# Closing the first experts inside the second attention: two batches in front, the others three batches ahead

### Which function is being tuned?

```python
x = x + tanh(g_xattn[0]) * L0_xattn(layernorm(x), ctx)
x = x + tanh(g_ffn[0]) * L0_ffn(layernorm(x))        # two expert rows per token, weighted by its gates
x = x + tanh(g_xattn[1]) * L1_xattn(layernorm(x), ctx)  # 16 heads of depth 16: softmax(q k / 4) v
x = x + tanh(g_ffn[1]) * L1_ffn(layernorm(x))
return x
```

### Which lines change?

The closing stage keeps batches 0 and 1. Batch 2 is closed in the attention's prologue. Batch n+3 is closed during the attention's batch n: its sums at steps 0 and 1, its statistics at step 3, its root at step 4, its normalisation at step 6 and its turning (a new side job XC) at step 9; the rows of the batch after it are gathered at step 5. The queries of the next pair move from steps 1 and 3 to steps 12 and 14. In the prologue keys come ahead of queries, and among the transfers of a pair the stacked queries come behind the stacked keys. The weight splits and fills of the closing stage are put in another order.

```diff
@@ -286,6 +286,9 @@
 HALF = (slice(0, P // 2), slice(P // 2, P))
 
 
+CLOSED_FIRST, CLOSE_AHEAD = 2, 3
+
+
 class Job:
 
 
@@ -329,8 +332,10 @@
 
     after, nxt, prev, older = batch + 2, batch + 1, batch - 1, batch - 2
     jobs = []
-    if not odd and h in (1, 3):
-        jobs.append(("Q", after, (h // 2, None)))
+    if not odd and h in (12, 14):
+        jobs.append(("Q", after, (h // 2 - 6, None)))
+    if h == 9:
+        jobs.append(("XC", batch + CLOSE_AHEAD, ()))
     if h in (2, 4):
         jobs.append(("K", after, (h // 2 - 1,)))
     if h == 5:
@@ -1158,14 +1163,16 @@
             walk(dve, part)
 
 
-def attention1(nc, t, dram, inputs):
+def attention1(nc, t, dram, closing, inputs):
 
     dv, n = DK1, "a1_"
-    prologue = [("Q", 0, (c, None)) for c in range(DC)] + [("K", 0, (c,)) for c in range(DC)]
+    prologue = [("K", 0, (c,)) for c in range(DC)] + [("Q", 0, (c, None)) for c in range(DC)]
     prologue += [("V", 0, (k,)) for k in range(KT)] + [("K", 1, (c,)) for c in range(DC)]
+    prologue += [("XC", b, ()) for b in range(CLOSED_FIRST, CLOSE_AHEAD)]
     SCORE_BANKS, BANKS, AHEAD = 3, 2, 8
     TURN_AFTER, VALUES_AFTER = 3, 4
-    plan = Plan(side_jobs1, prologue, ("K", "Q", "V", "XT"), ("K", "Q", "RB", "OP", "XT"), BANKS, 2)
+    plan = Plan(side_jobs1, prologue, ("K", "Q", "V", "XT", "XC"), ("K", "Q", "RB", "OP", "XT", "XC"),
+                BANKS, 2)
 
     with ExitStack() as ctx:
         def sb(name, shape, dt=F32):
@@ -1338,10 +1345,10 @@
                 if name == "prologue":
                     load_context(1)
                     stack_masks(0, 0)
+                    store_keys(name, 0, 0)
                     store_queries(name, 0, 0, 0)
-                    store_keys(name, 0, 0)
+                    stack_keys(0, 0)
                     stack_queries(0, 0)
-                    stack_keys(0, 0)
                     load_context(2)
                     store_keys(name, 0, 1)
                     stack_queries(0, 1)
@@ -1356,9 +1363,9 @@
                     load_context(2 * pair + 3)
                     store_keys(name, pair, 2)
                     store_queries(name, pair, 0, pair + 1)
-                    stack_queries(pair + 1, 0)
                     stack_masks(pair, 2)
                     stack_keys(pair, 2)
+                    stack_queries(pair + 1, 0)
                     load_context(2 * pair + 4)
                     store_keys(name, pair, 3)
 
@@ -1387,6 +1394,9 @@
                                          [w[:, d, :] for w in wv], d == 0, d == DC - 1)
                 elif j.kind == "Q":
                     c = j.args[0]
+                    if j.pair >= 0:
+                        turned_in = plan.latest(name, pair, j, "XC")
+                        pe.wait_ge(job_dve, plan.count(turned_in, "dve"))
                     for d in range(DC):
                         ins = three_pass(pe, bank[:, 0:2 * S], [w[:, d, c * P:(c + 1) * P] for w in wq],
                                          [x[:, d, xcols(b, 2 * S)] for x in t.xT], d == 0, d == DC - 1)
@@ -1406,6 +1416,11 @@
                     for c in range(DC):
                         ins = pe.transpose(bank[:, c * S:(c + 1) * S], t.xn[:, c * P:(c + 1) * P],
                                            t.ident[0:S, 0:S])
+                elif j.kind == "XC":
+                    pe.wait_ge(closing.xn_done, b + 1)
+                    for c in range(DC):
+                        ins = pe.transpose(bank[:, c * S:(c + 1) * S], closing.xn[b % 2][:, c * P:(c + 1) * P],
+                                           t.ident[0:S, 0:S])
                 ins.then_inc(job_done, 1)
 
             def scores_of(name, pair, local, h):
@@ -1486,11 +1501,17 @@
 
             def part(name, pair):
                 if name == "prologue":
+                    for b in range(CLOSED_FIRST, CLOSE_AHEAD):
+                        closing.root(pool, b)
                     split_low(1, 1)
                     split_low(2, 0)
                     return
                 for local, h in steps(name):
-                    p = back_of(name, pair, local, 1)
+                    p, new = back_of(name, pair, local, 1), 2 * pair + local + CLOSE_AHEAD
+                    if h == 4 and new < B:
+                        closing.root(pool, new)
+                    if h == 5 and new + 1 < B:
+                        closing.gather(pool, new + 1)
                     if h == 3 and p is not None:
                         spread_inverse(p)
                     if h == 9 and p is not None:
@@ -1546,7 +1567,7 @@
                     (k,) = j.args
                     ins = act.copy(V[j.batch % 2][:, k, :, 0:dv],
                                    bank[0:KR, 0:D].rearrange("k (h v) -> k h v", v=dv))
-                elif j.kind == "XT":
+                elif j.kind in ("XT", "XC"):
                     ins = act.copy(t.xT[0][:, :, xcols(b)], bank[:, 0:DC * S].rearrange("p (c s) -> p c s", s=S))
                 ins.then_inc(job_act, 1)
 
@@ -1636,10 +1657,17 @@
             def part(name, pair):
                 if name == "prologue":
                     for j in plan.of(name, pair):
+                        if j.kind == "V" and j.args == (0,):
+                            for b in range(CLOSED_FIRST, CLOSE_AHEAD):
+                                closing.add_half(dve, b)
+                                closing.add_rest(dve, b)
+                                closing.new_stats(dve, b)
+                        if j.kind == "XC":
+                            closing.norm(dve, j.batch)
                         read(name, pair, j)
                     return
                 for n_step, (local, h) in enumerate(steps(name)):
-                    p = back_of(name, pair, local, 1)
+                    p, new = back_of(name, pair, local, 1), 2 * pair + local + CLOSE_AHEAD
                     if name != "tail":
                         maximum(name, pair, local, h)
                     back = lagged(name, local, h, TURN_AFTER)
@@ -1647,6 +1675,15 @@
                         copy_turned(pair, *back)
                     for j in plan.of(name, pair, steps(name)[n_step - 1]) if n_step else ():
                         read(name, pair, j)
+                    if new < B:
+                        if h == 0:
+                            closing.add_half(dve, new)
+                        if h == 1:
+                            closing.add_rest(dve, new)
+                        if h == 3:
+                            closing.new_stats(dve, new)
+                        if h == 6:
+                            closing.norm(dve, new)
                     if p is not None:
                         if h == 2:
                             dve.wait_ge(exped, H * (p + 1))
@@ -2171,14 +2208,20 @@
             pool.indirect_dma_start(self.y[k][c][:], None, self.dram["moe_y"],
                                     bass.IndirectOffsetOnAxis(self.t.y_slots[:, i, c:c + 1], 0)).then_inc(self.y_in[k], 16)
 
-    def add_to_x(self, dve, i):
+    def add_half(self, dve, i):
         t, k = self.t, i % self.DEPTH
         dve.wait_ge(self.y_in[k], 32 * (i // self.DEPTH + 1))
         dve.scalar_tensor_tensor(out=t.x[:, i, :], in0=self.y[k][0][:], scalar=t.gates[:, i, 0:1], in1=t.x[:, i, :],
                                  op0=ALU.mult, op1=ALU.add).then_inc(self.half_added, 1)
+
+    def add_rest(self, dve, i):
+        t, k = self.t, i % self.DEPTH
         dve.wait_ge(self.half_added, i + 1)
         dve.scalar_tensor_tensor(out=t.x[:, i, :], in0=self.y[k][1][:], scalar=t.gates[:, i, 1:2], in1=t.x[:, i, :],
                                  op0=ALU.mult, op1=ALU.add).then_inc(self.x_done, 1)
+
+    def new_stats(self, dve, i):
+        t = self.t
         dve.wait_ge(self.x_done, i + 1)
         dve.bn_stats(self.stats[i % 2][:], t.x[:, i, :]).then_inc(self.stats_done, 1)
         dve.wait_ge(self.stats_done, i + 1)
@@ -2196,7 +2239,6 @@
 
     def norm(self, dve, i):
         dve.wait_ge(self.root_done, i + 1)
-        wait(dve, self.x_turned, i - 1)
         dve.tensor_scalar(self.xn[i % 2][:], self.t.x[:, i, :], self.mv[i % 4][:, 0:1],
                           self.rstd[:, i % 4:i % 4 + 1], ALU.subtract, ALU.mult).then_inc(self.xn_done, 1)
 
@@ -2239,7 +2281,6 @@
         one_row = ctx.enter_context(nc.sbuf_tensor("c_one_row", [P, 2], F32))
         inputs.stage(ctx)
         block = ctx.enter_context(nc.Block())
-        LOW_LAG = 3
 
         @block.sync
         def _(sp):
@@ -2254,22 +2295,25 @@
 
         @block.tensor
         def _(pe):
-            for b in range(B):
+            closing.turn_x(pe, 0)
+            inputs.bv_through_wo(pe)
+            for b in range(1, CLOSED_FIRST):
                 closing.turn_x(pe, b)
-            inputs.bv_through_wo(pe)
 
         @block.vector
         def _(dve):
-            for b in range(B + LOW_LAG):
-                if b < B:
-                    closing.add_to_x(dve, b)
-                if 1 <= b <= B:
```

(36 more changed lines are left out.)

### What does the profiler show before the change?

One profiled execution on the slowest core, in us unless ns is written; L12 is line 12 of the kernel. 1 busy time (PEld: TensorE's weight loads), 2 busy tenths in 40 slices (PEclk: granted clock), 3 DMA queues, 4 the chain that ended last, 5 costly groups with the idle time before them and its releaser, 6 DMA issues. The chain is left out here.

```text
span 1680.4 us, 33926 instructions
## 1 busy us (share of the span) xinstructions
PE 1445.3 (86%) x12036; PEld 1264.2 (75%) x12036; DVE 989.8 (59%) x2337; ACT 900.3 (54%) x2314; POOL 497.9 (30%) x529
## 2 busy tenths in 40 slices
PE   1899999999999999971999996136999999749998
PEld 0778888888887878761999996026888888639998
DVE  6455656565656555563444443564777777656666
ACT  3455445544554455431888885125888877622222
POOL 4112222232222222233656564750122112130000
PEclk9999999999999999985999998557999999869999
DMA  4211111111111110003766662118887787151100
GB/s 156 92 35 35 40 40 40 40 39 40 40 40 40 40 38 8 6 11 103 273 224 239 231 237 72 54 55 155 148 155 141 139 149 134 18 192 40 50 11 20
DMA packets 100331, 151.85 MB, mean 90 GB/s; under 512 B 25942, under 2 KB 86942, under 8 KB 99878
## 3 DMA queue, kind: packets, MB, share of 16 engines
q1 hardware_dynamic: 96070, 143.11, 31.9%
q0 software_dynamic: 4096, 6.57, 1.4%
HBM read 124.24 MB, written 41.91 MB: 99 GB/s over the span
## 5 line engine op out<-in xcount | busy, mean ns | idle before, releaser
L966 ACT ACTIVATE a_probs<-a_ps_scores,a_minus_max 100x361 f32<-100x361 f32 x256 | 144.7, 565 | 192.1 <-DVE a_minus_max L1029 192.1
L1590 DVE TENSOR_REDUCE a_minus_max<-a_ps_scores 100x1 f32<-100x361 f32 x256 | 133.2, 529 | 79.3 <-PE a_ps_scores L1416 77.3
L1029 DVE TENSOR_REDUCE a_minus_max<-a_ps_scores 100x2 f32<-100x722 f32 x128 | 116.2, 908 | 105.0 <-PE a_ps_scores L845 104.1
L1036 DVE COPY a_probsT<-a_ps_probsT 121x600 f32<-121x600 f32 x128 | 99.9, 780 | 131.4 <-PE a_ps_probsT L854 131.4
L1520 ACT ACTIVATE a_probs<-a_ps_scores,a_minus_max 100x361 f32<-100x361 f32 x256 | 147.1, 576 | 21.9 <-DVE a_minus_max L1590 20.9
L854 PE MATMUL a_ps_probsT<-identity,a_probs 100*121 100x100 f32 x768 | 142.9, 295 | 1.3 <-DVE a_probsT L1036 1.1
L854 PEld LDWEIGHTS a_ps_probsT<-identity,a_probs 100*121 100x121 f32 x768 | 100.4, 183 | 49.3 <-issue 32.6
L103 PE MATMUL a_ps_ring<-a_ctxT_hi,a_wk_hi 128*128 128x362 f32 x320 | 119.6, 374 | 11.6 <-DVE a_xn_plus_bo L1075 3.7
L1425 PE MATMUL a_ps_probsT<-identity,a_probs 100*121 100x100 f32 x768 | 121.4, 267 | 3.1 <-DVE a_probsT L1596 2.9
L1425 PEld LDWEIGHTS a_ps_probsT<-identity,a_probs 100*121 100x121 f32 x768 | 116.9, 187 | 7.0 <-issue 5.8
L103 PE MATMUL a_ps_ring<-a_wv_hi,a_ctxT_hi 128*121 128x512 f32 (+1 forms) x288 | 113.4, 394 | 0.4 <-DVE a_kT_lo L1610 0.2
(11 more groups left out here) (377 smaller groups left out, 4597.6 us busy)
## 6 DMA issues: line engine op xcount, KB each, us to landing
e_w_raw<-in_moe_w_dram SPq DMA_DIRECT2D x80, 512.0 KB, 6.5
a_keys_stacked<-keys_scratch SPq DMA_DIRECT2D x96, 181.0 KB
moe_x_scratch<-in_ctxT_dram SPq DMA_DIRECT2D x16, 1008.0 KB
a_ctx_raw<-in_ctxT_dram SPq DMA_DIRECT2D x33, 361.0 KB, 7.1
e_gate<-gates_scratch SPq DMA_DIRECT2D x4, 1600.0 KB, 7.0
keys_scratch<-a_kT_hi SPq DMA_DIRECT2D x16, 362.0 KB, 8.4
keys_scratch<-a_kT_lo SPq DMA_DIRECT2D x16, 362.0 KB, 9.2
e_x_rows<-moe_x_scratch SPq DMA_DIRECT2D x20, 256.0 KB, 2.8
```

The source lines that it names most:

```text
L966: act.activation(probs[h % 4][:, 0:SC], s_ps[h % 2][0:S, 0:SC], ACT.Exp, bias=minus_max[:, h % 4:h % 4 + 1], accum_out=row_sum[:, local, h ...
L1029: dve.tensor_reduce(minus_max[:, h % 4:h % 4 + 2], s_both[0:S, :, 0:SC], AX.X, ALU.max, negate=True).then_inc(neg_max, 1)
L1036: dve.tensor_copy(pT[h // 2 % 2][:], t_both[0:KR, :, 0:KT * S].rearrange("k a (t s) -> k a t s", s=S))\
L1590: dve.tensor_reduce(minus_max[:, h % 4:h % 4 + 1], s_ps[score_bank(local, h)][0:S, 0:SC], AX.X, ALU.max, negate=True).then_inc(neg_max, 1)
```

### How long did it take before?

| | before |
|---|---|
| median of 3 runs, us | 1681.12 (1679.77 to 1681.75) |
| the profiled execution, us | 1682.11 |
| its span, us | 1680.4 |
| TensorE matmul busy | 1445.3 us, 86% |
| VectorE busy | 989.8 us, 59% |
| ScalarE busy | 900.3 us, 54% |
| GpSimd busy | 497.9 us, 30% |

### What happened to the run time?

The kernel now needs 2.5% less time.

The changed kernel takes 1639.1 us (median of 4 runs, 1634.64 to 1640.46) against 1680.44 us for the kernel before in the same comparison: ratio 0.9746, 95% interval 0.9727 to 0.9765. The span of the profiled execution goes from 1680.4 to 1638.7 us.

The account below looks back on a forecast made before the run. The VectorE-GpSimd hand-over was taken to bound the closing stage, with TensorE the fullest engine in the attention. Terms -53 - 3 + 8 + 6 - 3 = -45 took 1681 to about 1636 us, range 1620 to 1652.

Parts of the forecast that it names:

- nothing but the hand-over between VectorE and GpSimd: Closing stage: this alone sets the pace, 3.81 us a batch, VectorE waiting 1.19 us for GpSimd's root and 0.25 us for a gather.
- 14 x 3.81 = 53 us: Closing stage: fourteen of sixteen batches leave it at 3.81 us each, so 53 us go.
- 3 us more from a better order: Closing stage and prologue: better-ordered weight loads, splits and fills, and keys stored ahead of queries, save 3 us more.
- 8 for VectorE: Attention: VectorE gets about 2.4 us a batch, 33 us over fourteen batches; a quarter, 8 us, is charged.
- 6 for TensorE: Attention: two transposes a batch cost TensorE at most 11 us, about 6 us at full clock.
- The later queries: Attention: moving queries from steps 1 and 3 to 12 and 14 gains perhaps 3 us, since they shared two banks.
- its sentence on the other side: Attention: VectorE becomes the limit, gathers arrive late, later queries delay every second batch; over 4 us a batch, near 1690 us; slower 0.02.
- 8 + 6 - 3 = 11 us: Attention: charges of 8 us for VectorE and 6 us for TensorE, less 3 us gained by moving the queries.

### Why the prediction came out as it did

The main cause of the measured gain is that fourteen batches left a stage in which GpSimd's own list, two gathers and a root for each batch, set 3.8 us per batch while TensorE idled. From the last store of the first experts' rows to the first score of the second attention the trace has 110.0 us before and 53.8 us after. With six batches in front instead of two that way took 68.5 us, and the kernel 14.2 us more: 3.55 us for each batch put back. Two things took a part of it back in the attention: one late context in each pair of batches, 10 to 12 us by the traces of the attention and 8 to 11 us by the kernels' times, and the closing work itself, 9 to 10 us and 5 to 8 us by the same two measures. Late queries also gave the attention something, about 5 us.

- **What set the pace of the closing stage: missed, without harm to the sum.** The prediction named "nothing but the hand-over between VectorE and GpSimd". From 1055 to 1105 us of the kernel before, GpSimd's gathers and roots took 42.1 of 50 us and short gaps 8.3 us, with no wait for VectorE among them; the root started 0.03 us after GpSimd's own gather had ended and 0.24 us after VectorE's statistics. The sum used the measured distance of two batches, 3.81 us, so it did not suffer. But GpSimd's work was not weighed where it went: it found room there, since GpSimd was busy for 8.40 of 40 us in the attention.
- **The size of the gain: right.** 14 x 3.81 = 53 us were forecast to go and 3 us more from a better order; the stretch lost 56.2 us. The 3 us did not come where they were placed. The prologue took 23 us before and after: with the keys stored first its first score waits 7.5 us for the queries where it had waited 11.5 us for the keys. They came inside the closing block, which lost 56.3 us. At the 3.7 us for each batch that six in front instead of two show in the trace, fourteen make about 51 us (an estimate), and the order has about 5 us.
- **The closing work in the attention: size too large, its parts not shown.** 14 us were charged, 8 for VectorE and 6 for TensorE. Leaving the work out made the kernel 7.7 us faster (1639.1 to 1631.45 us), and 5.4 us where no context was late (1628.46 to 1623.06 us). Between the first and the last score it was 10.3 us (317.8 to 307.5) and 8.6 us (306.0 to 297.4). In the latter two traces the work adds 25.2 us of busy time to VectorE, 36.4 us to GpSimd and 5.6 us to TensorE, and the attention grows by 8.6 us, so most of it ran in idle time. Which engine's share made the 8.6 us wasn't tried.
- **The later queries: the term of the sum that failed.** "Moving the queries from steps 1 and 3, between the keys' jobs at 2 and 4, to 12 and 14 gives back perhaps 3 us, since they shared two banks there." The wait for a bank behind the keys did not move: 6.2 us in 11 times before, 5.9 us in 11 times after, over 240 us each. Instead the store of the queries now came just ahead of the stacking in the one list of transfers, the context behind it was issued 11.9 us instead of 9.5 us after the split ahead of it and was late once in every pair, ScalarE waited 10.4 us for it in 240 us and TensorE's values 9.3 us behind ScalarE. With only the queries and their stacking moved, the kernel before took 1689.53 us against 1682.8. With the context issued right behind the stores of the queries, the changed kernel took 1628.46 us instead of 1639.1. The same move of the context in the kernel before brought nothing (1681.72 against 1684.22 us, within the interval). The prediction had seen this danger, but only in its sentence on the other side ("the later queries hold up every second batch"), not in the sum.
- **The sum for the attention hit by luck.** It had 8 + 6 - 3 = 11 us, and the trace has 11.3 us, out of other terms. From 306.5 us in the kernel before the attention goes to 297.4 us in the changed kernel without closing work and with the context ahead (-9.1), to 306.0 us with the closing work (+8.6) and to 317.8 us with the late contexts (+11.8). Of the 9.1 us, 3.5 us lie between two executions of kernels with the same time (306.5 and 303.0 us, the latter with only the context ahead in the kernel before); 5.6 us are left to the later queries, their transfers and the rest of the new order. Each of these figures is from a single trace. So 14 us were charged for work that cost 9 to 10 there, the later queries gained more than the 3 us, by another way, and the late contexts were not in the sum.
- **What was left over.** The trace after is 5.1 us longer before any changed instruction runs (1042.3 against 1037.2 us at the last store of expert rows). Over all runs that mark lies from 1037.2 to 1039.0 us in kernels built on the one before and from 1038.0 to 1043.8 us in those built on the changed one. Whether that is chance wasn't tried.
- **A gain of the queries' move for itself.** With neither late contexts nor closing work a pair takes 38.0 us with late queries and 38.7 us with early ones, 0.7 us a pair, some 5 us in seven. That is an estimate from the distances of ScalarE's splits, and it agrees with the 5.6 us above. In the early kernel TensorE also waits 2.2 us in 6 times for VectorE's turned copies, and in the late one it does not; what the rest is stays open.

### What carries over to other kernels?

Before a stage is called bound by hand-overs, add up the list of each engine with its gaps: here GpSimd's filled the stage, though the profile called it busy for only 8.4 of 10 us. Such a stage can be moved, batch by batch, under one where another engine is full and that one idles: 110 us became 53.8, and the work cost 5 to 10 us where it went. Before a job is moved to a later step, follow what its result starts: a transfer that is issued in order takes its new place in the list, and everything behind it is late as well. Look for the last item in that list and for the engine that waits for it in order; here one load put ahead gave 10.6 us back.

### What did the runs show of the hardware that was not expected?

A wait of few us on TensorE can cost more than itself. After its 3.31 us without work (to 1136.81 us) the changed kernel's score matmuls at 1138.05 and 1138.93 us took 0.60 us where they took 0.39 us before it. From 1120 to 1360 us each of six windows of 40 us holds one late context; three of them have a granted clock of 0.96, 0.96 and 0.91, so a part of them ran at 1.2 GHz instead of 2.4 GHz, and three have 1.00. With the context ahead all six have 1.00. Why only three of the six waits were followed by a fall stays open.

One of VectorE's sums takes far longer beside GpSimd. In the closing stage after the change (VectorE, then GpSimd's timeline):

```profile
1053.82 0.48 DVE L2214 SCALAR_TENSOR_TENSOR x_rows<-c_y,token_gates,x_rows 100x256 f32<-100x256 f32 x1 [1.30 <-DMA c_y<-moe_y_scratch,token_y_slots]
1054.34 1.91 DVE L2220 SCALAR_TENSOR_TENSOR x_rows<-c_y,token_gates,x_rows 100x256 f32<-100x256 f32 x1
```

```profile
1054.24 1.73 POOL L521 TENSOR_TENSOR a_ctxT_lo<-a_ctx_raw,a_ctxT_hi 128x722 fp32r<-128x722 f32 x1
```

Of two sums of the same shape, the one before GpSimd starts takes 0.48 us, and the one that begins 0.10 us after a GpSimd subtraction of 1.73 us takes 1.91 us; it ends 0.28 us after that subtraction. The Trainium skill, in SBUF — State Buffer, section "SBUF: two separate sides", says that a VectorE operation with two SBUF inputs and a GpSimd operation that reads SBUF take turns on a shared port pair, the first one for its whole instruction; the trace agrees with that. Inside the attention these sums were not slowed: from 1120 to 1360 us the two sums of a batch took 0.47 us each on average (22 of them).
